# Graph layers, polynomial attention and experts on 10,000 rows: the attention mix of ten tiles moved into the chain of graph layers

## What was changed

After `neighbours` 0 and again after `neighbours` 1, a new stage (`filling`) does the attention mix of five tiles each, the last tile of every second group: it loads their phi_q and `xb` into buffers of the gathered rows that are free by then, scales, transposes, splits and multiplies, adds the product to `xb`, and stores `xb` back. The work of its first two tiles on GpSimd and VectorE is placed into the last steps of the neighbour stage; everything else comes between the neighbour stage and the layer in each engine's program. The layer's first transposes on TensorE wait for the last addition of the filling. In pass D the eighth tile of each loop body has no feature path, no transposes of features and no 12 matmuls, and its residual is `xh` alone; the counts of the semaphores are changed to match (`mixed`). Loads of phi_q in pass D are as before.

```diff
@@ -713,6 +730,9 @@
         self.junk, self.z = shared[0:PT, 3 * J:3 * J + 2, :], shared[0:PT, 3 * J + 2:4 * J + 2, :]
         self.ss, self.floor, self.rnorm = (w.sb(n, [PT, J]) for n in ("ss", "floor", "rnorm"))
         self.ht = [w.sb(f"ht{i}", [P, 2, C, PT], F32R) for i in "hl"]
+        self.den, self.den_eps, self.rden = (w.sb(n, [PT, 5, H]) for n in ("den", "den_eps", "rden"))
+        self.filled = [w.sem(n) for n in ("q_in", "x_in", "w_done", "den_done", "eps_done", "rden_done", "qn_done", "tq_full",
+                                        "tq_hi", "tq_lo", "mix_full", "x_done", "x_out")]
         self.got = w.sb("got", [PT, T, D])
...
@@ -750,6 +770,10 @@
         if ahead:
             weights_ready(sp)
             ahead.load(sp)
+        if fill:
+            sp.wait_ge(split_lo, T - 4)
+            fill.load(sp)
         for r in range(J):
             sp.wait_ge(z_out[r], 16 * (T // J))
...
@@ -767,6 +791,8 @@
                 pool.wait_ge(z_done, n + 1)
                 pool.indirect_dma_start(out=k.ps[l][:, :], in_offset=None, in_=z[:, q, :], compute_op=ALU.add,
                                         out_offset=bass.IndirectOffsetOnAxis(ap=k.rows[:, n:n + 1], axis=0)).then_inc(z_out[q], 16)
+            if fill and T - 3 <= s < T - 1:
+                fill.weigh(pool, s - (T - 3))
 
         rows_ready(pool)
         for n in range(AHEAD):
...
@@ -860,6 +886,8 @@
             if ok(n):
                 dve.wait_ge(agg_hi, n + 1)
                 dve.tensor_tensor(aggs[1][:, r, :, :], agg[:, r, :, :], aggs[0][:, r, :, :].bitcast(F32), ALU.subtract).then_inc(agg_lo, 1)
+            if fill and s >= T - 2:
+                fill.scaled(dve, s - (T - 2))
         start.vector(dve)
         dve.memset(agg[:, 1, :, :], 0.0).then_inc(carry_zero, 1)
         dve.wait_ge(carry_zero, 1)
...
@@ -913,6 +941,7 @@
                 store_pair(sp, k.ps[l], pout, group(s, j), j - 1, p_out[j // 2])
         for i in range(2):
             load_pair(sp, pin, k.ps[l - 1], 0, 2 * i, p_in[i])
+        store_mixed(sp)
         steps(sp, body)
 
...
@@ -1133,7 +1165,108 @@
         dve.wait_ge(edge_step, 9)
 
     return Stage(sync, gpsimd, scalar, tensor, vector, weights_ready, rows_ready, stored,
-                 Start(at_scalar, at_tensor, at_vector, row_there, split_hi, split_lo))
+                 Start(at_scalar, at_tensor, at_vector, row_there, split_hi, split_lo, matrix_split))
+def filling(k, l, m_hi, m_lo, N, room, matrix_split):
+    U, F, NF = 2 * J, N // PT // (4 * J), 5
+    assert F == NF
+    Q, X, W, Z = 0, NF, 2 * NF, 2 * NF + 2
+    got, pt, pp, qt = room.got, room.pt, room.pp, room.ht
+    den, den_eps, rden = room.den, room.den_eps, room.rden
+    (q_in, x_in, w_done, den_done, eps_done, rden_done, qn_done, tq_full, tq_hi, tq_lo, mix_full, x_done, x_out) = room.filled
+    base = NF * l
+    def tiles(dram):
+        v = dram.rearrange("(g q j) d -> q g j d", q=PT, j=J)
+        for a, b in ((0, PA), (PA, PT)):
+            yield slice(a, b), v[a:b, 2 * NF * l + 1:2 * NF * (l + 1):2, J - 1, :]
+    def load(sp):
+        for part, view in tiles(k.phi_q):
+            sp.dma_start(got[part, Q:Q + NF, :], view).then_inc(q_in, 16)
+        for part, view in tiles(k.xb):
+            sp.dma_start(got[part, X:X + NF, :], view).then_inc(x_in, 16)
+    def store(sp):
+        sp.wait_ge(x_done, base + NF)
+        for part, view in tiles(k.xb):
+            sp.dma_start(view, got[part, X:X + NF, :]).then_inc(x_out, 16)
+    def stored(eng):
+        eng.wait_ge(x_out, 32 * (l + 1))
+    def weigh(pool, i):
+        pool.wait_ge(q_in, 32 * (l + 1))
+        need(pool, den_done, base + i - 1)
+        pool.tensor_tensor(got[:, W + i % 2, :], got[:, Q + i, :], k.ksum[:, :], ALU.mult).then_inc(w_done, 1)
+    def gpsimd(pool):
+        for i in range(2, NF):
+            weigh(pool, i)
+    def scaled(dve, i):
+        dve.wait_ge(w_done, base + i + 1)
+        dve.tensor_reduce(den[:, i, :], got[:, W + i % 2, :].rearrange("p (h r) -> p h r", h=H), AX.X, ALU.add).then_inc(den_done, 1)
+        dve.wait_ge(den_done, base + i + 1)
+        dve.tensor_scalar(den_eps[:, i, :], den[:, i, :], DEN_EPS, None, ALU.add).then_inc(eps_done, 1)
+        dve.wait_ge(eps_done, base + i + 1)
+        dve.reciprocal(rden[:, i, :], den_eps[:, i, :]).then_inc(rden_done, 1)
+        dve.wait_ge(rden_done, base + i + 1)
+        need(dve, tq_full, base + i - 1)
+        dve.tensor_tensor(got[:, Z + i % 2, :].rearrange("p (h r) -> p h r", h=H), got[:, Q + i, :].rearrange("p (h r) -> p h r", h=H),
+                          rden[:, i, :].unsqueeze(2).broadcast_to([PT, H, R]), ALU.mult).then_inc(qn_done, 1)
+    def vector(dve):
+        for i in range(NF):
+            dve.wait_ge(tq_hi, base + i + 1)
+            dve.tensor_tensor(qt[1][:, i % 2, :, :].rearrange("p c t -> p (c t)"), pt[i % 2][:, 0:GT],
+                              qt[0][:, i % 2, :, :].rearrange("p c t -> p (c t)").bitcast(F32), ALU.subtract).then_inc(tq_lo, 1)
+            if i + 2 < NF:
+                scaled(dve, i + 2)
+            if i:
+                add(dve, i - 1)
+        add(dve, NF - 1)
+    def add(dve, i):
+        dve.wait_ge(x_in, 32 * (l + 1))
+        dve.wait_ge(mix_full, base + i + 1)
+        dve.tensor_tensor(got[:, X + i, :], pp[i % 2][0:PT, :], got[:, X + i, :], ALU.add).then_inc(x_done, 1)
+    def scalar(act):
+        for i in range(NF):
+            act.wait_ge(tq_full, base + i + 1)
+            need(act, mix_full, base + i - 1)
+            act.activation(qt[0][:, i % 2, :, :].rearrange("p c t -> p (c t)"), pt[i % 2][:, 0:GT], ACT.Copy).then_inc(tq_hi, 1)
+    def tensor(pe):
+        def turn(i):
+            pe.wait_ge(qn_done, base + i + 1)
+            need(pe, tq_lo, base + i - 1)
+            for c in range(C):
+                mm = pe.transpose(pt[i % 2][:, c * PT:(c + 1) * PT], got[:, Z + i % 2, c * P:(c + 1) * P], k.ident[0:PT, 0:PT])
+            mm.then_inc(tq_full, 1)
+        matrix_split(pe)
+        turn(0)
+        for i in range(NF):
+            if i + 1 < NF:
+                turn(i + 1)
+            pe.wait_ge(tq_lo, base + i + 1)
+            need(pe, x_done, base + i - 1)
+            for c in range(C):
+                mm = three(pe, pp[i % 2][0:PT, :], qt[0][:, i % 2, c, :], qt[1][:, i % 2, c, :], m_hi[:, c, :], m_lo[:, c, :], c == 0, c == C - 1)
+            mm.then_inc(mix_full, 1)
+    def emptied(pe):
+        pe.wait_ge(x_done, base + NF)
+    return Filling(load, store, stored, weigh, scaled, gpsimd, scalar, tensor, vector, emptied)
 
 
...
 
     with Pass(nc, "n") as w:
         room = Room(w, k, acc, E)
         m = attention_matrix(Part(w, "m"), k, arg, acc, m_hi, m_lo, N, E, room)
-        z0 = neighbours(Part(w, "z0"), k, arg, 0, N, E, room, m.rows_ready, m.stored, m.weights, m.start)
-        l1 = layer(Part(w, "l1"), k, arg, 1, N, E, room, z0.weights)
-        z1 = neighbours(Part(w, "z1"), k, arg, 1, N, E, room, l1.rows_ready, l1.stored, nothing, Start(nothing, l1.weights, nothing))
-        l2 = layer(Part(w, "l2"), k, arg, 2, N, E, room, z1.weights)
-        z2 = neighbours(Part(w, "z2"), k, arg, 2, N, E, room, l2.rows_ready, l2.stored, nothing, Start(nothing, l2.weights, nothing))
+        f0 = filling(k, 0, m_hi, m_lo, N, room, m.start.matrix_split)
+        z0 = neighbours(Part(w, "z0"), k, arg, 0, N, E, room, m.rows_ready, m.stored, m.weights, m.start, f0)
+        l1 = layer(Part(w, "l1"), k, arg, 1, N, E, room, both(z0.weights, f0.emptied))
+        f1 = filling(k, 1, m_hi, m_lo, N, room, nothing)
+        z1 = neighbours(Part(w, "z1"), k, arg, 1, N, E, room, both(l1.rows_ready, f0.stored), l1.stored, nothing, Start(nothing, l1.weights, nothing), f1)
+        l2 = layer(Part(w, "l2"), k, arg, 2, N, E, room, both(z1.weights, f1.emptied))
+        z2 = neighbours(Part(w, "z2"), k, arg, 2, N, E, room, both(l2.rows_ready, f1.stored), l2.stored, nothing, Start(nothing, l2.weights, nothing))
         last_in, last_zero = w.sem("last_in"), w.sem("last_zero")
         block = w.block()
 
...
@@ -1173,10 +1314,11 @@
         def _(sp):
             m.sync(sp)
             z0.sync(sp)
-            l1.sync(sp)
+            l1.sync(sp, f0.store)
             z1.sync(sp)
-            l2.sync(sp)
+            l2.sync(sp, f1.store)
             l2.rows_ready(sp)
+            f1.stored(sp)
             load_last(sp)
             z2.sync(sp)
             sp.wait_ge(last_in, 16 * (4 + 4 + NE + 2 + 4))
...
@@ -1185,8 +1327,10 @@
         def _(pool):
             m.gpsimd(pool)
             z0.gpsimd(pool)
+            f0.gpsimd(pool)
             l1.gpsimd(pool)
             z1.gpsimd(pool)
+            f1.gpsimd(pool)
             l2.gpsimd(pool)
             pool.memset(k.w2_raw[:, FE // P, :], 0.0).then_inc(last_zero, 1)
             pool.memset(k.b1_raw[:, :], 0.0).then_inc(last_zero, 1)
...
@@ -1288,6 +1438,10 @@
         def ok(n):
             return not isinstance(n, int) or 0 <= n < NT
 
```

(100 more changed lines are left out.)

## The computation

```python
# x is 10000 x 512, E = 2500 edges, 3 graph layers, 8 heads of 64, 8 experts of 32
def gnn(x, src, dst, W_self, W_neigh, b):
    h = x
    for l in range(3):
        h_neigh = segment_sum(h[src], dst) / deg
        rst = relu(h @ W_self[l] + h_neigh @ W_neigh[l] + b[l])
        h = rst / max(norm(rst), 1e-12)
    return h

def mix(x, ...):
    phi_q, phi_k = sketch_p4(q, qG1, qG2), sketch_p4(k, kG1, kG2)
    kv, ksum = einsum('bhsr,bhsd->bhrd', phi_k, v), phi_k.sum(axis=2)
    num = einsum('bhqr,bhrd->bhqd', phi_q, kv)
    den = einsum('bhqr,bhr->bhq', phi_q, ksum) + 1e-6
    return (num / den[..., None]) @ Wp + bp

xn = layernorm(x)
x = x + gnn(xn, ...) + mix(xn, ...)
x = x + ffn(layernorm(x))        # 8 experts, the 2 best of each row
```

## Baseline

| | value |
|---|---|
| time, median of 3 | 2649.36 us (2646.24 to 2651.16) |
| the profiled execution's own time | 2649.02 us |
| span of the profiled execution | 2647.4 us |
| mean granted TensorE clock, of full speed | 0.975 |
| TensorE matmuls busy | 2498.8 us, 94% |
| VectorE busy | 1609.1 us, 61% |
| ScalarE busy | 1131.8 us, 43% |
| GpSimd busy | 1247.8 us, 47% |

### One profiled run, no edit

One profiled execution on the slowest core, in us unless ns is written; L12 is line 12 of the kernel. 1 busy time (PEld: TensorE's weight loads), 2 busy tenths in 40 slices (PEclk: granted clock), 3 DMA queues, 4 the chain that ended last, 5 costly groups with the idle time before them and its releaser, 6 DMA issues. The chain is left out here.

```text
span 2647.4 us, 46949 instructions
## 1 busy us (share of the span) xinstructions
PE 2498.8 (94%) x13266; PEld 2107.0 (80%) x13266; DVE 1609.1 (61%) x3868; ACT 1131.8 (43%) x2237; POOL 1247.8 (47%) x1681
## 2 busy tenths in 40 slices
PE   5999999999999999988799999799996899999997
PEld 4888888888888888876588878588875688888886
DVE  4555555455545545536555567455564688888886
ACT  2323322332322332323344435344433777777773
POOL 2544434444534454436422237222266667666662
PEclk8999999999999999998899999899998999999999
DMA  6433444433344433347577776677795344444441
GB/s 168 101 97 93 124 124 104 107 99 93 99 128 119 107 103 95 93 125 145 107 242 241 239 222 115 188 241 237 237 205 90 111 147 148 145 141 148 153 134 55
DMA packets 180624, 375.39 MB, mean 142 GB/s; under 512 B 84519, under 2 KB 85287, under 8 KB 177599
## 3 DMA queue, kind: packets, MB, share of 16 engines
q1 hardware_dynamic: 108544, 322.79, 40.2%
q0 software_dynamic: 72000, 51.68, 11.8%
HBM read 174.24 MB, written 220.21 MB: 149 GB/s over the span
## 5 line engine op out<-in xcount | busy, mean ns | idle before, releaser
L580 DVE SCALAR_TENSOR_TENSOR a_ztl<-a_ring,a_zb,a_zth 128x500 fp32r<-128x500 f32 x160 | 116.4, 738 | 349.3 <-ACT a_zth L493 349.3
L88 PE MATMUL n_pp<-w_self_h,n_hth 128*125 128x512 f32 x640 | 266.7, 417 | 0.5 <-DVE n_htl L945 0.5
L90 PE MATMUL a_ring<-a_xth,a_w_lo 128*128 128x500 f32 x640 | 254.9, 398 | 0.0
L89 PE MATMUL n_pp<-w_self_l,n_hth 128*125 128x512 f32 x640 | 254.2, 397 | 0.0
L88 PE MATMUL a_ring<-a_xth,a_w_hi 128*128 128x500 f32 x640 | 250.0, 391 | 4.2 <-issue 4.2
L90 PE MATMUL n_pp<-w_self_h,n_htl 128*125 128x512 f32 x640 | 253.4, 396 | 0.0
L515 ACT ACTIVATE a_gz<-a_ring 125x256 f32<-125x256 f32 x320 | 122.2, 382 | 304.6 <-PE a_ring L90 304.5
L89 PE MATMUL a_ring<-a_xtl,a_w_hi 128*128 128x500 f32 x640 | 249.9, 390 | 0.0
L950 DVE TENSOR_TENSOR shared<-n_pp,bias 125x512 f32<-125x512 f32 x160 | 110.7, 692 | 214.1 <-PE n_pp L90 214.1
L961 ACT ACTIVATE shared<-shared,n_rnorm 125x512 f32<-125x512 f32 x160 | 115.8, 724 | 258.6 <-POOL n_rnorm L926 258.6
L924 POOL TENSOR_SCALAR n_floor<-n_ss 125x1 f32<-125x1 f32 x160 | 38.1, 238 | 390.6 <-DVE shared L937 390.6
(11 more groups left out here) (239 smaller groups left out, 7631.5 us busy)
## 6 DMA issues: line engine op xcount, KB each, us to landing
shared<-kept_p SPq DMA_DIRECT2D x120, 448.0 KB
kept_h<-shared SPq DMA_DIRECT2D x80, 448.0 KB
kept_p<-shared SPq DMA_DIRECT2D x80, 448.0 KB
kept_xb<-in_x SPq DMA_DIRECT2D x20, 1000.0 KB, 6.4
kept_xb<-bp POOLq DMA_DIRECT2D x20, 1000.0 KB, 23.1
a_x<-in_x SPq DMA_DIRECT2D x20, 896.0 KB
kept_h<-a_xn SPq DMA_DIRECT2D x40, 448.0 KB
kept_p<-a_pout SPq DMA_DIRECT2D x40, 448.0 KB
```

Of the source, the lines that this page charges most:

```text
L88: pe.matmul(out, a_hi, b_hi, start=first, stop=False)
L89: pe.matmul(out, a_hi, b_lo, start=False, stop=False)
L90: return pe.matmul(out, a_lo, b_hi, start=False, stop=last)
L580: dve.scalar_tensor_tensor(zt[1][:, m, :], ring[m][:, 0:GT], zb[:, i, m:m + 1], zt[0][:, m, :].bitcast(F32), ALU.add, ALU.subtract).then_i ...
```

## Timing with the edit

Run time went up by 0.81%.

| | before | after |
|---|---|---|
| time | 2650.26 us, median of 4 (2646.24 to 2652.29) | 2670.14 us, median of 4 (2666.38 to 2674.57) |
| ratio | | 1.0081, 95% interval 1.0069 to 1.0093 |
| span of the profiled execution | 2647.4 us | 2667.3 us |
| TensorE matmuls busy | 2498.8 us | 2515.0 us |
| TensorE's waits for the first tiles of layers 1 and 2 | 37.1 us | 7.9 us, and 10.6 us inside the fillings |

The account below looks back on a forecast made before the run. TensorE's own order of matmuls was taken to bound pass D, and its standstill of 37.1 us ahead of layers 1 and 2 to be fillable: 2649 - 25 (pass D) + 13 (two gaps) = 2637 us, range 2623 to 2651.

Parts of the forecast that it names:

- TensorE bounds pass D: Pass D: TensorE's own matmul order sets the 7.0 us tile; lightening ten tiles takes off 32 us, 25 us kept.
- 0.7 us per tile: Pass D, lightened tiles: deducted from each tile's 3.2 us because the norm's chain before y isn't shortened.
- TensorE never waits: Pass D, stretch shown: no TensorE waits, so its own matmuls were taken to bound a tile of 7.0 us.
- strongest contrary case: TensorE stalls 1.5 us per lightened tile, pass D gives 17 us, low-clock filling delays each layer 11 us: 2654 us.
- the filling costs 13 us over both gaps: Before layers 1 and 2: each starts 6 to 8 us later, less low clock gives back 1 us; 13 us together.
- 6 to 8 us later: Start of each of layers 1 and 2, against before, as VectorE begins its sums only after the filling's last addition.
- 20 to 24 us after the neighbour stage: Filling: expected time of its last addition, after which VectorE begins the layer's sums, 3.0 us before the first transposes.
- 1.3 us each: Filling: time of each GpSimd weight multiplication, placed between the row additions.

## Looking back

### Why the prediction was wrong

**The outcome.** The prediction was 2637 us, faster by 12; measured were 2670.14 us against 2650.26, slower by 20 (ratio 1.0081). The main cause is that the work put between a neighbour stage and a layer makes both layers start later, by 13.1 and 14.5 us: it takes TensorE 23.9 and 23.4 us where its idle gaps were 18.2 and 18.9 us, it delays the end of the neighbour stages, and the layer begins only behind it. With this part alone the kernel took 2676.02 us against 2649.39. Pass D, relieved of ten mixes, gives back only 7 us where 25 were forecast: with that part alone it took 2642.97 us against 2649.39.

**That TensorE bounds pass D, so that ten tiles without their mix give back 25 of the 32 us of work taken off it.** The work taken off was sized rightly (12 matmuls 0.23 us apart and four transposes are 3.2 us). But TensorE was the bound by a small margin only. A tile's y, the output of the layer norm that ScalarE writes, was ready 0.13 to 0.71 us ahead of its transposes in the steady part of the kernel before; two tiles of its timeline:

```profile
2368.22 0.82 ACT L1489 ACTIVATE d_y<-d_x,d_shift,d_rstd 125x512 f32<-125x512 f32 x1 [0.96 <-POOL d_shift L1360]
2369.54 0.59 PE L1417 MATMUL d_b_ty<-ident,d_y 125*128 125x125 f32 x4
...
2375.20 0.82 ACT L1489 ACTIVATE d_y<-d_x,d_shift,d_rstd 125x512 f32<-125x512 f32 x1 [1.02 <-POOL d_shift L1360]
2376.59 0.59 PE L1417 MATMUL d_b_ty<-ident,d_y 125*128 125x125 f32 x4
```

y ends at 2369.04 and its transposes start at 2369.54, 0.50 us later; at the next tile 0.57 us. Whatever TensorE gains on one tile beyond that it spends waiting. In the changed kernel, beside a tile without its mix:

```profile
2349.66 0.50 PE L88 MATMUL d_b_w<-d_w,d_st 128*125 128x512 f32 x1 [0.63 <-DVE d_st L1823]
...
2351.79 0.81 ACT L1643 ACTIVATE d_y<-d_x,d_shift,d_rstd 125x512 f32<-125x512 f32 x1
...
2352.66 0.54 PE L1571 MATMUL d_b_ty<-ident,d_y 125*128 125x125 f32 x3 [1.10 <-ACT d_y L1643]
```

Of 3.2 us per loop body of eight tiles 0.94 us arrive (56.40 to 55.46 us). The prediction had seen this chain and took off 0.7 us per tile for it; it is 2.3 us. The first body, where TensorE waited 4.10 us for y and then ran at a granted clock of 0.50 over 6 us, even became 2.4 us longer. Together the term was mis-sized by 18 us over pass D. The failed step is that it read "TensorE never waits" as room of 3 us: a row with no waits tells that the others are in time, not how far ahead they are. That the bunching is at fault, and not the load of the other engines, was shown by the kernel before with as many matmuls left out, but two in each of seven tiles of eight: the time fell by 17.5 us (2630.98 against 2648.47 us), and pass D by 12.7 us in the profiled execution, where the ten tiles without a mix gave 6.8. And the prediction's strongest contrary case had the stall at 1.5 us a tile; that too was low. Where the lightened tile stands doesn't save it: with the sixth tile of eight lightened instead of the eighth the wait came in one piece of 2.46 us, the granted clock behind it was 0.57 over 4 us, and the kernel took 2655.90 us, slower than with all mixes done.

**That the filling costs 13 us over both gaps.** Measured were 27.6 us. The prediction let each layer start 6 to 8 us later, as the filling's last addition would come 20 to 24 us after the neighbour stage and VectorE begins the layer only then. That order was right: the last addition ended 24.5 and 25.4 us after TensorE's last matmul of the stage, and from that matmul to the layer's first transposes 9.5 and 9.6 us more passed than before. That is somewhat more than the 6 to 8. The other 8.5 us are a term that the prediction put at nothing: the two neighbour stages themselves became longer (84.3 and 83.4 us, before 80.6 and 78.6). The failed step is the price of GpSimd's multiplications, which was taken as their own 1.3 us each. In the record VectorE's instructions next to them last 3.32 us instead of 0.69 (the split of a weight chunk) and 1.72 to 3.78 us instead of 0.17 (eps added to 8 numbers a row). That holds up the last neighbour tiles, the last row addition, and the first tiles of the filling, behind which TensorE runs at a granted clock of 0.50. With these multiplications on VectorE itself, and nothing else changed, the kernel took 2656.70 us against 2649.39 (ratio 1.0027), and the two layers started 7.0 and 7.4 us later than before: 14.4 us, near the 13 us of the prediction. The Trainium skill, in "SBUF — State Buffer", section "Who interferes with whom", says that a VectorE instruction with two inputs in SBUF contends with a GpSimd instruction that reads SBUF, that a `tensor_scalar` in a mode that uses both port pairs can contend with GpSimd too, and that whoever issues first then holds the shared pair for the whole instruction while the other blocks fully. The traces agree in which instructions were long: the split has two SBUF inputs and the addition of eps is a `tensor_scalar` (that it used both port pairs is not shown), while a reduction of VectorE that ran at 1304.89 us, as GpSimd multiplied, kept its 0.69 us. Which side came first can't be read from them: the instructions of 3.32 and 3.78 us began, in the record, 0.71 and 0.47 us before the multiplication beside them, and the second lasted over two multiplications.

**What stays open.** Giving the multiplications to VectorE also took away VectorE's wait for one that stands behind a row addition in GpSimd's program, 2.64 us at the first filling; how much of the 13 us gained is this and how much the blocking, no run tells. The 14 us of the filling that remain with the multiplications moved are told from the timelines (the filling is longer than the gap of 18.2 us, and the layer's first sums stand behind it in VectorE's program); no run took them apart. That the clock's fall, and not the wait alone, makes the kernel with the sixth tile lightened slower than before is read from its windows; it was not tried without it.

### What to carry to other kernels

Before work is taken off the busiest engine in one lump, look at how far ahead of it the others are: the distance between the end of what it needs and its use is about all that one tile can give back, so spread the relief over the tiles. Idle time of one engine can be filled only if the filling ends within it on every engine that the next stage needs, in program order. And GpSimd elementwise work beside VectorE's in the same buffers is priced by what it does to VectorE's instructions, even one of 8 numbers a row.

### What the runs showed of the hardware

- A VectorE `tensor_scalar` on 125x8 numbers took 0.17 us with GpSimd idle, and 1.72, 1.99, 2.59 and 3.78 us beside GpSimd multiplications of 125x512; in the last case it lasted until two of them, back to back, were over (3.27 us).
- A VectorE subtraction of 128x512 with two inputs in SBUF took 0.69 us in the kernel before, and 3.32 us beside a GpSimd multiplication. With the filling alone it took 3.47, 3.08 and 3.08 us at three such places.
- The record's length of a GpSimd multiplication doesn't show that VectorE slowed it: most in the changed kernel have some 2.05 us, but so has the one at 1302.78 us, beside which VectorE was idle (2.08 us, and the next began 1.25 us after it). In pass D before, the mean was 1.30 us.
- In steady pass D, TensorE waits of 0.63 and 1.10 us at one tile left the granted clock at 1.00, while one of 2.46 us in the kernel with the sixth tile lightened was followed by a granted clock of 0.57 over 4 us, and one of 4.10 us, at the first lightened tile of the changed kernel, by 0.50 over 6 us.
